# The order of TensorE's steps inside a slot of a pipelined pair of attentions

### Which function is being tuned?

```python
# x: (16, 128, 256); 16 heads of 16 in the self-attention, latent width L = 64
absorbed_k = (W_q @ W_uk).reshape(H, DH, L)
c_kv = _layernorm(einsum('bsd,ld->bsl', x, Wd_kv), gamma, beta)
tmp = einsum('bshd,hdl->bhsl', x.reshape(B, S, H, DH), absorbed_k)
scores = where(causal, einsum('bhsl,btl->bhst', tmp, c_kv) / sqrt(DH), -inf)
v_full = einsum('btl,dl->btd', c_kv, W_uv).reshape(B, S, H, DH)
ctx = einsum('bhst,bthd->bshd', softmax(scores), v_full).reshape(B, S, D)
x = _layernorm(x + einsum('bsd,od->bso', ctx, W_o))
...
# cross-attention to the context, over split heads
qk = einsum('bdm,bdn->bmn', qh, kh) * scale
x = _layernorm(x + einsum('bmn,bcn->bcm', softmax(qk), vh).reshape(...))
```

### Which lines change?

In PE's program of the second layer's attentions, the bank of transposed scores moves from second place in the slot (behind the bank of scores) to last place, behind all other steps of that slot. No other engine's order changes. The rest of the diff gives the numeric offsets names with the same values, and the range of slots loses one slot at either end in which no step falls.

```diff
             for s in SLOTS:
                 kind, b, n = query_lane.slot.get(s, (None, 0, 0))
...
                 if kind == "cross":
                     cross_scores(b, n)
-                kind, b, n = key_lane.slot.get(s, (None, 0, 0))
-                if kind == "own":
-                    own_keys(b, n)
-                if kind == "cross":
-                    cross_keys(b, n)
-                if (b := batch_at(s, 4)) is not None:
+                if (b := batch_at(s, TURN_OWN_MAXIMA)) is not None:
                     own_maxima(b, s)
...
-                if (b := batch_at(s, -19)) is not None:
+                if (b := batch_at(s, TURN_X3)) is not None:
                     turn_x3(b, s)
...
-                if (b := batch_at(s, -11)) is not None:
+                if (b := batch_at(s, MAKE_KEYS_VALUES)) is not None:
                     make_keys_values(b)
+                kind, b, n = key_lane.slot.get(s, (None, 0, 0))
+                if kind == "own":
+                    own_keys(b, n)
+                if kind == "cross":
+                    cross_keys(b, n)
```

More of the change, by code:

```diff
@@ L1548, in second_layer_attentions @@
         block = ctx.enter_context(nc.Block())
-        query_lane = Lane(0, ((32, 4), (40, 4)), SELF1.banks, CROSS1.banks)
-        key_lane = Lane(9, ((49, 8),), SELF1.banks, CROSS1.banks)
-        SLOTS = range(-36, WINDOW * (B - 1) + 76)
+        OWN_SCORES, CROSS_SCORES, OWN_KEYS, CROSS_KEYS = 0, ((32, 4), (40, 4)), 9, ((49, 8),)
+        GATHER, LOAD_ROWS, COMBINE, COMBINED_MOMENTS, ROOT_M, KEEP_ROWS, LAY_X3, TURN_X3, COPY_X3 = -35, -33, -24, -23, -23, -21, -20, -19, -19
+        MAKE_LATENT, LATENT, ROOT_L, LATENT_END, TURN_LATENT, COPY_LATENT, MAKE_KEYS_VALUES, COPY_KEYS_VALUES = -18, -16, -16, -13, -12, -12, -11, -11
+        SPLIT_FIRST, STACK_FIRST, SPLIT_REST, SPLIT_SECOND, STACK_SECOND, SPLIT_LAST, STACK_THIRD = -10, -9, -9, -7, -6, -6, -5
+        OWN_TWO, TURN_OWN_MAXIMA, OWN_ROWS, OWN_VALUES, COPY_OUT, TURN_OUT, OWN_HEADS, TURN_HEADS, COPY_HEADS, MAKE_O, OWN_SUM, ROOT_A, OWN_END = 3, 4, 4, 14, 15, 16, 18, 19, 19, 20, 21, 21, 22
+        LOAD_CONTEXT, SPLIT_KEYS, STACK_KEYS, SPLIT_QUERIES, STACK_QUERIES, TURN_CONTEXT, COPY_CONTEXT, CROSS_TWO, TURN_CROSS_MAXIMA, CROSS_ROWS = 11, 15, 21, 23, 24, 39, 39, 43, 44, 44
+        CROSS_VALUES, CROSS_VALUES_END, COPY_CROSS_OUT, CROSS_RECIPS, LAY_RECIPS, SPREAD_SUMS, CROSS_HEADS, MAKE_Y, CROSS_SUM, CROSS_MOMENTS, ROOT_X, CROSS_END = 56, 58, 59, 61, 62, 64, 65, 66, 67, 68, 68, 71
+        STORE_ROWS, TURN_X5, COPY_X5, MAKE_QUERIES, COPY_QUERIES, STORE_QUERIES = 71, 72, 72, 73, 73, 74
+        query_lane = Lane(OWN_SCORES, CROSS_SCORES, SELF1.banks, CROSS1.banks)
+        key_lane = Lane(OWN_KEYS, CROSS_KEYS, SELF1.banks, CROSS1.banks)
+        SLOTS = range(GATHER, WINDOW * (B - 1) + STORE_QUERIES + 1)
         SIDE = 16 * len(TERMS)
@@ L1602, in _ @@
             for s in SLOTS:
-                if (b := batch_at(s, -33)) is not None and b >= 2:
+                if (b := batch_at(s, LOAD_ROWS)) is not None and b >= 2:
                     load_rows(b)
-                if (b := batch_at(s, -9)) is not None:
+                if (b := batch_at(s, STACK_FIRST)) is not None:
                     stack_self(b, 0)
-                if (b := batch_at(s, -6)) is not None:
+                if (b := batch_at(s, STACK_SECOND)) is not None:
                     stack_self(b, 1)
-                if (b := batch_at(s, -5)) is not None:
+                if (b := batch_at(s, STACK_THIRD)) is not None:
                     stack_self(b, 2)
-                if (b := batch_at(s, 11)) is not None:
+                if (b := batch_at(s, LOAD_CONTEXT)) is not None:
                     load_context(b)
-                if s == 18:
+                if s == SPLIT_KEYS + 3:
                     for source, dst in RETRIEVAL_LOADS:
                         sp.dma_start(t[dst][:, :, :], d[source].rearrange("(n p) f -> p n f", p=P)).then_inc(t["retrieval_loaded"], 16)
-                if (b := batch_at(s, 21)) is not None:
+                if (b := batch_at(s, STACK_KEYS)) is not None:
                     stack_cross(b, 1)
-                if (b := batch_at(s, 24)) is not None:
+                if (b := batch_at(s, STACK_QUERIES)) is not None:
                     stack_cross(b, 0)
-                if (b := batch_at(s, 71)) is not None:
+                if (b := batch_at(s, STORE_ROWS)) is not None:
                     store_rows(b)
-                if (b := batch_at(s, 74)) is not None:
+                if (b := batch_at(s, STORE_QUERIES)) is not None:
                     store_queries(b)
@@ L1669, in turn_x3 @@
                     pe.wait_ge(v_copied, b)
-                if batches_before(s, 39) > 0:
-                    pe.wait_ge(xv_copied, batches_before(s, 39))
+                if batches_before(s, COPY_CONTEXT) > 0:
+                    pe.wait_ge(xv_copied, batches_before(s, COPY_CONTEXT))
                 pe.wait_ge(x3_laid, b + 1)
@@ L1693, in turn_context @@
             def turn_context(b, s):
-                pe.wait_ge(v_copied, batches_before(s, -11))
+                pe.wait_ge(v_copied, batches_before(s, COPY_KEYS_VALUES))
                 pe.wait_ge(kv_loaded[b % 3], 16 * (b // 3 + 1))
@@ L1701, in own_maxima @@
                 pe.wait_ge(negmax_a_made, b + 1)
[L1702 to L1705, removed]
+                if batches_before(s, CROSS_ROWS) > 0:
+                    pe.wait_ge(rows_x_made, batches_before(s, CROSS_ROWS))
+                if batches_before(s, COPY_QUERIES) > 0:
+                    pe.wait_ge(queries_copied, batches_before(s, COPY_QUERIES))
                 turn_maxima(pe, small_bank, two_a, ident16[:, :]).then_inc(negmax_a_turned, 1)
@@ L1709, in cross_maxima @@
                 pe.wait_ge(negmax_x_made, b + 1)
-                pe.wait_ge(rows_a_made, batches_before(s, 4))
-                if batches_before(s, 73) > 0:
-                    pe.wait_ge(queries_copied, batches_before(s, 73))
+                pe.wait_ge(rows_a_made, batches_before(s, OWN_ROWS))
+                if batches_before(s, COPY_QUERIES) > 0:
+                    pe.wait_ge(queries_copied, batches_before(s, COPY_QUERIES))
                 turn_maxima(pe, small_bank, two_x, ident16[:, :]).then_inc(negmax_x_turned, 1)
@@ L1760, in turn_x5 @@
             def turn_x5(b, s):
-                pe.wait_ge(rows_a_made, batches_before(s, 4))
-                pe.wait_ge(rows_x_made, batches_before(s, 44))
+                pe.wait_ge(rows_a_made, batches_before(s, OWN_ROWS))
+                pe.wait_ge(rows_x_made, batches_before(s, CROSS_ROWS))
                 if b >= 1:
@@ L1781, in _ @@
                     cross_scores(b, n)
+                if (b := batch_at(s, TURN_OWN_MAXIMA)) is not None:
+                    own_maxima(b, s)
+                if (b := batch_at(s, TURN_CROSS_MAXIMA)) is not None:
+                    cross_maxima(b, s)
+                if (b := batch_at(s, OWN_VALUES)) is not None:
+                    own_values(b)
+                if (b := batch_at(s, CROSS_VALUES)) is not None:
+                    cross_values(b, 0)
+                if (b := batch_at(s, CROSS_VALUES_END)) is not None:
+                    cross_values(b, GROUP)
+                if (b := batch_at(s, TURN_OUT)) is not None:
+                    turn_out(b)
+                if (b := batch_at(s, TURN_HEADS)) is not None:
+                    turn_heads(b)
+                if (b := batch_at(s, MAKE_O)) is not None:
+                    make_o(b)
+                if (b := batch_at(s, SPREAD_SUMS)) is not None:
+                    spread_sums(b)
+                if (b := batch_at(s, MAKE_Y)) is not None:
+                    make_y(b)
+                if (b := batch_at(s, TURN_X5)) is not None:
+                    turn_x5(b, s)
+                if (b := batch_at(s, MAKE_QUERIES)) is not None:
+                    make_queries(b)
+                if (b := batch_at(s, TURN_CONTEXT)) is not None:
+                    turn_context(b, s)
+                if (b := batch_at(s, TURN_X3)) is not None:
+                    turn_x3(b, s)
+                if (b := batch_at(s, MAKE_LATENT)) is not None:
+                    make_latent(b)
+                if (b := batch_at(s, TURN_LATENT)) is not None:
+                    turn_latent(b)
+                if (b := batch_at(s, MAKE_KEYS_VALUES)) is not None:
+                    make_keys_values(b)
                 kind, b, n = key_lane.slot.get(s, (None, 0, 0))
@@ L1786, in _ @@
                     cross_keys(b, n)
-                if (b := batch_at(s, 4)) is not None:
[L1788 to L1812, removed]
-                if (b := batch_at(s, -19)) is not None:
[L1814 to L1818, removed]
-                if (b := batch_at(s, -11)) is not None:
-                    make_keys_values(b)
         @block.scalar
@@ L1925, in _ @@
                     exponential(kind, b, n)
-                if (b := batch_at(s, 4)) is not None:
```

(77 more changed lines are left out.)

### What did one profiled run look like?

The page is one execution under the profiler, slowest core; times in us unless marked ns, Lnnn a source line. Parts: engine busy times, 40 slices in busy tenths (PEclk is TensorE's granted clock), DMA queues, the critical chain, the costliest instruction groups (busy, mean ns, idle before and its releaser), DMA issues. The chain is left out here.

```text
span 1905.0 us, 29364 instructions
## 1 busy us (share of the span) xinstructions
PE 1466.9 (77%) x9284; PEld 879.7 (46%) x9409; DVE 994.8 (52%) x2728; ACT 569.4 (30%) x1154; POOL 366.6 (19%) x499
## 2 busy tenths in 40 slices
PE   2368878777878777219999999448888887699997
PEld 1134444444444443106556655235555554366664
DVE  6156666665666653302222222337877864367775
ACT  0123333343433333001111111224555554223231
POOL 2121112121112110140000000335554440000000
PEclk9979999999999997659999999567998998699999
DMA  3522322223322320560011110264443431200000
GB/s 110 200 49 54 52 46 49 45 48 56 52 47 47 47 41 13 197 220 22 28 33 33 33 33 16 74 155 104 112 113 100 101 85 31 75 1 12 12 1 23
DMA packets 173965, 122.41 MB, mean 64 GB/s; under 512 B 33387, under 2 KB 163571, under 8 KB 173873
## 3 DMA queue, kind: packets, MB, share of 16 engines
q1 hardware_dynamic: 158032, 102.41, 22.7%
q10 hardware_dynamic: 12768, 10.49, 1.7%
q0 software_dynamic: 3072, 8.39, 1.5%
HBM read 47.54 MB, written 21.76 MB: 36 GB/s over the span
## 5 line engine op out<-in xcount | busy, mean ns | idle before, releaser
L936 ACT ACTIVATE first_probs<-pair 128x512 f32<-128x512 f32 x320 | 177.5, 595 | 132.1 <-PE pair L435 129.1
L476 DVE TENSOR_REDUCE first_negmax_x<-bank 128x2 f32<-128x512 f32 x256 | 168.7, 684 | 61.7 <-PE bank L420 54.9
L435 PE MATMUL pair<-kept_stack_cross 98*128 98x256 bf16 x768 | 152.5, 282 | 10.8 <-ACT first_probs L936 6.7
L420 PE MATMUL bank<-kept_stack_cross 96*128 96x256 bf16 x768 | 156.9, 288 | 3.4 <-issue 1.7
L1831 ACT ACTIVATE second_probs<-pair 128x512 f32<-128x512 f32 x192 | 113.7, 597 | 126.7 <-PE pair L435 124.0
L1383 PE MATMUL pair<-kept_w,experts_hidden_t 128*128 x416 | 142.6, 486 | 0.0
L413 PE MATMUL bank<-kept_mask_q,kept_ident 128*128 128x512 bf16 x232 | 92.9, 401 | 56.8 <-DMA kept_stack_cross<-first_parts_x_q 30.6
L476 DVE TENSOR_REDUCE second_negmax_x<-bank 128x2 f32<-128x512 f32 x128 | 88.5, 692 | 59.4 <-PE bank L420 51.8
L420 PEld LDWEIGHTS bank<-kept_stack_cross 96*128 96x128 bf16 x768 | 77.5, 104 | 63.9 <-issue 24.7
L1964 POOL DMA_INDIRECT second_routed<-expert_out,kept_slots x32 | 32.6, 1019 | 360.7 <-POOLq L105 353.1
L1383 PEld LDWEIGHTS pair<-kept_w,experts_hidden_t 128*128 128x128 f32 x416 | 77.0, 190 | 51.1 <-issue 45.9
(11 more groups left out here) (426 smaller groups left out, 2959.5 us busy)
## 6 DMA issues: line engine op xcount, KB each, us to landing
kept_stack_self<-first_parts_a SPq DMA_DIRECT2D x128, 64.0 KB, 3.1
kept_w<-in_L_ffn_W SPq DMA_DIRECT2D x8, 1024.0 KB, 15.2
kept_stack_self<-second_parts_a SPq DMA_DIRECT2D x128, 64.0 KB, 2.9
kept_stack_cross<-first_parts_x_k SPq DMA_DIRECT2D x96, 64.0 KB
kept_stack_cross<-first_parts_x_q SPq DMA_DIRECT2D x96, 64.0 KB
kept_stack_cross<-second_parts_x_k SPq DMA_DIRECT2D x96, 64.0 KB, 2.6
kept_stack_cross<-second_parts_x_q SPq DMA_DIRECT2D x96, 64.0 KB
experts_expert_rows<-by_expert SPq DMA_DIRECT2D x39, 128.0 KB, 2.0
```

Source lines behind the costliest of these rows:

```text
L420: mm = pe.matmul(out, q, k, start=mask is None, stop=True, skip_group_check=True)
L435: mm = pe.matmul(out, k, q, start=mask is None, stop=True, skip_group_check=True)
L476: return dve.tensor_reduce(negmax[:, 2 * n:2 * n + 2], bank[:, :].rearrange("p (m t) -> p m t", t=D), AX.X, ALU.max, negate=True)
L936: act.activation(probs[(phase + n) % PROBS][:, :], key_bank[n % KEYBANKS][:, :], ACT.Exp, scale=att.scale).then_inc(probs_made, 1)
```

### How long did it take before?

| | before |
|---|---|
| median of 3 (range) | 1903.18 us (1901.72 to 1915.38) |
| profiled execution: time, span | 1906.83 us, 1905.0 us |
| mean granted PE clock of the profiled execution | 0.923 of full speed |
| busy in the span: PE, DVE, ACT, POOL | 77%, 52%, 30%, 19% |
| busy from 1350 to 1400 us (within the second layer's attentions): PE, DVE, ACT | 40.97, 40.70, 29.56 us of 50 |

### What did the forecast say?

PE, in order and some 80% busy, was taken to wait most for ACT's permuted rows. A loss of 2.3 us per batch over 14 batches, 32 us, gave 1935 us, 1912 to 1957 in 8 cases of 10.

### Did it help?

Change in run time: +3.3%.

| | before | after |
|---|---|---|
| median (range) | 1902.91 us (1901.72 to 1915.38) | 1971.2 us (1966.45 to 1972.6) |
| span of the profiled execution | 1905.0 us | 1969.7 us |
| mean granted PE clock of the profiled execution | 0.923 | 0.908 |

The change made the kernel slower: ratio 1.033, 95% interval 1.0301 to 1.036, some 68 us where 32 us was forecast.

What follows compares the result with a forecast made beforehand.

Steps and rivals of the forecast that it cites:

- The main cause: A later transposed bank delays each slot's exponential, then ACT's copies behind it, then PE's next-slot steps that need those copies.
- the two places that matter: The slot turning the own maxima, 1.1 us slip to the transposes; the latent and x5 copies, perhaps 0.9 us.
- Its sum: Loss per batch over all terms: 1.1 + 0.6 + 0.4 + 0.2, 2.3 us.
- From the own maxima to x3: Bank behind four transposes (0.42) and spreading of sums (0.30), itself 0.21 us; exponential, copy and chain slip about 1.1 us.
- Behind x3: Next bank and exponential come between transposes and their copy; making of y covers only part, about 0.6 us more lost.
- Around x5 and the queries: Latent and x5 copies may lose 0.9 us one slot behind the batch's boundary; DVE's backlog absorbs half, 0.4 us counted.
- The bank no longer fills the waits for maxima: Banks of 0.21 us no longer fill PE's waits for maxima; 0.2 us per batch.
- The count of 14 batches: Batches that bear the 2.3 us loss, the first ones left out because they wait for DMA anyway; 32 us.
- The way to be faster that was named: Other steps issue 0.2 to 0.4 us earlier; two gains per batch give about 13 us, 1890 us; over 1% faster: 0.07.

### Why the direction was right and the size was wrong

In this part, "own maxima" are the row maxima of the self-attention's scores and "cross maxima" those of the cross-attention's; TensorE turns both and ScalarE copies them. x3 are the rows that enter the second layer, the latent rows are made from them, and x5 are the rows behind the cross-attention, from which queries are made. A "batch" with a number in us is the time from one batch's own maxima to the next one's, as a mean of nine in the steady middle of the pipeline.

**The main cause is the one forecast.** ScalarE does a slot's exponential ahead of the slot's copies. With the transposed bank in last place on TensorE, the exponential starts at the end of TensorE's slot, the copies after it, and TensorE stands in the next slot in front of steps that need those copies. With TensorE's order left as changed and ScalarE's exponential moved behind its copies, the kernel took 1918.4 us instead of 1971.2 us, and a batch 21.80 us (21.72 before the change, 26.52 after).

**The prediction named the two places that matter.** It expected the loss in the slot that turns the own maxima and in the two slots around x5 and the queries. The bank last in the first of these alone cost 25 us, in the other two alone 30 us, and in the remaining nine slots together about 9 us, nearly all of it behind the steady pipeline. The two single costs contain what the clock and, in the second, GpSimd added.

**Its sum failed: 2.3 us per batch were counted, the steady batches lost 4.8 us.** Term by term:

- *From the own maxima to x3, counted 1.1 us; measured 1.7 us where no other wait is added.* (4.77 to 4.79 us with the bank behind, against 3.0 to 3.1; in the mean of nine batches it is 2.5 us, with the lower clock and a wait for another of ScalarE's copies in it.) The chain was right: the copy of the maxima, the DMA issues behind it, ScalarE's permuting of the x3 rows, TensorE's transposes. But the spreading of the sums, a step of TensorE ahead of the bank, was priced by its weight loads, 0.30 us. It occupies TensorE far longer: on the timeline before, its matmul starts at 1380.28 and the next bank's matmul at 1381.14 us, 0.86 us later (0.87 us after, 1561.19 to 1562.06). The bank, and the exponential with it, had to wait for that; weight loads were no measure of this step.
- *Behind x3, counted 0.6 us; not found in the batch.* The copy of the transposed x3 rows does come later, 1.22 us behind the transposes instead of 0.51 us. At the full clock the making of the latent rows slips by 0.3 us of that (1.37 to 1.68 us), and the next stretch, to the cross maxima, shrinks by more (3.0 to 2.4 us). With the bank last in the nine slots that include this one, a batch took 21.69 us, against 21.72 us before as the mean of nine and 21.2 us before at the full clock.
- *Around x5 and the queries, 0.9 us of which VectorE's backlog was to absorb half; none was absorbed.* The 0.9 us came as forecast (1.03 to 1.95 us from x5 to the queries). VectorE then ran out of banks (after, it idles 1.09 us for the last bank of scores at 1558.42 us, where before, at 1378.47 us, the bank was ready), and its two small operations on the own maxima, now later, fell on a time when GpSimd works: from the queries to the next own maxima it is 6.46 us instead of 5.50 us. So 1.8 us were lost where 0.4 us were counted, and this is the term that missed by most.
- *The bank no longer fills the waits for maxima, counted 0.2 us; no experiment tells it from the rest.*
- *Not in the sum: GpSimd.* After, in the batch at 1560 us:

```profile
1559.44 1.15 POOL L1983 TENSOR_TENSOR second_rest_a<-second_full_a,second_parts_a 128x512 f32<-128x512 f32 x1 [2.37 <-ACT second_parts_a L1869]
1559.46 1.17 DVE L485 TENSOR_TENSOR second_two_a<-second_negmax_a,second_two_a 128x16 bf16<-128x16 f32 x1
```

VectorE's operation on 128x16 elements ends at 1560.63 us, 0.04 us after GpSimd's; alone it takes 0.17 us. In the nine steady batches one of the two operations takes more than 1.1 us seven times after and once before. With GpSimd held back until this operation was done, the kernel took 1947.64 us, 24 us less. By itself the overlap is worth less than that: at the full clock a batch fell from 24.6 to 24.1 us, as TensorE then waited for another of ScalarE's copies, and most of the rest goes with the clock, which was at 1.00 in six of nine batches instead of three. The Trainium skill, page "SBUF — State Buffer", section "Who interferes with whom", says that a VectorE instruction with two inputs in SBUF contends with a GpSimd instruction that reads SBUF, and that whichever starts second is blocked until the first ends; the 1.17 us agree, with the end of the one at the end of the other.

- *Not in the sum: the granted clock.* Seven of nine steady batches before had a granted clock of 1.00, and took 21.2 us on average. After, three of nine had it, and took 24.6 us; the other six, at 0.81 to 0.93, took 27.5 us. TensorE had idled longer in these waits, and its steps then ran at the lower level: in one such batch it idled for 1.63 and 1.49 us, the granted clock from 1373.2 to 1376.5 us was 0.51, and a spreading of 1.02 us took 2.08 us. With idle matmuls put into its two longest waits all nine batches were at 1.00 and the kernel took 1948.97 us, 22 us less, though TensorE did more. The Trainium skill, page "TensorE: Matmul & The Clock Gate", section "What's actually happening", gives the two levels, 1.2 and 2.4 GHz; the doubled duration agrees.
- *Not in the sum: the drain.* Behind the last own maxima 10.6 us were lost. The prediction counted nothing for it. With the bank last only in the nine slots other than the three named above, nearly all of the loss lay here, 9.3 us. That the last batches' own chain is the path here, with few steps left to cover a late bank, is argued from the timeline and not shown. ScalarE's copies are not enough to explain it, as with the exponential behind them 10.0 us were still lost; and the granted clock from there to the end of the attentions was lower too, 0.78 after against 0.85 before. The cause of this part stays open.

So 3.4 of the 4.8 us per batch are there at the full clock, from the delayed copies and the GpSimd overlap that they lead into; the other 1.4 us are found only with the lower clock, and with the waits filled 1.6 us came back. The count of 14 batches was somewhat high. The first three of the 15 periods are as long as before (19.06, 32.9 and 19.03 us against 19.08, 32.74 and 18.79; in the second TensorE waits 12.8 and 12.9 us for a DMA), and the other twelve lost 4.5 us each.

**The way to be faster that was named**, that the other steps issue a bank earlier and their readers on VectorE close the loop, is not what binds: with the bank last in the nine other slots alone, where this gain is to be had without the three costly copies, a batch took 21.69 us against 21.72, and no less than the 21.2 us of the batches before that had the full clock, as all nine had here.

### What carries over to other kernels?

A step moved to the end of one engine's slot also moves everything that stands behind its reader on the other engines, so look first at what the reader's engine does next, and at whether someone waits for that. Price a step in a queue by the distance to the next step's start, not by its weight loads. When a loop through several engines gets longer, expect more than the sum of the delays: here the longer waits brought a lower granted clock and a more frequent overlap with GpSimd. Removing either alone gave back over 20 us, but in the second case most of it went with a higher clock, so such gains must not be added.

### What was not expected of the hardware?

- A VectorE operation on 128x16 elements took 0.17 us alone and up to 1.76 us beside GpSimd operations; holding GpSimd back by one wait per batch gave back 24 us, most of it together with a higher granted clock.
- Ten matmuls per batch that compute nothing of use made the kernel 22 us faster, with the granted clock at 1.00 in all nine steady batches where it had been 0.81 to 0.93 in six of nine batches.
